# Attention of the first two samples taken together and begun behind the stage before, and the last stage's first steps run inside the tail of the stage before it

## What was changed

In stage B the first two samples share one attention step: `samples(i, lag)` gives samples 0 and 1 for the first step of each kind, with banks and tiles of their own, and one sample a step from then on. The stage now has steps 1 to 19 where it had 0 to 20, and its expert products begin in step 3. The norms of samples 0 and 1, their transposes and a part of the weight splits run behind the steps of stage A (`early`), from its step 16 on; ACT's part of the splits moves into steps 7 to 14 of stage A. W2's low part is made two blocks at a time in steps 1 and 2. `before_b` is not waited for by the computing engines; single semaphores take its place. Steps -4 to 1 of stage D run behind the last six steps of stage C, one behind each, and `before_d` is gone, with single waits in its place. Three tiles of the overlaid memory are laid out in another order.

```diff
@@ -72,16 +72,20 @@
         return ((self.i if self.i is not None else self.u) - lag) % 2
 
 
-def pipeline(eng, lag, step, lead=0):
+def pipeline(eng, lag, step, lead=0, behind=None):
 
     for i in range(-lead, B + lag):
         step(Step(i))
-
-
-def pipeline_of_two_layers(eng, lag, step, lead):
+        if behind is not None:
+            behind(i)
+
+
+def pipeline_of_two_layers(lag, step, lead, next_from, next_step):
 
     for i in range(-lead, 2 * B + lag):
         step(Step(i, layers=2))
+        if i >= next_from[0]:
+            next_step(i - next_from[0] + next_from[1])
 
...
+        SPLIT_STEPS = range(7, 15)
...
+                if s.i in SPLIT_STEPS:
+                    act.wait_ge(in_b, 32)
+                    for j in (s.i - SPLIT_STEPS[0]) * 2, (s.i - SPLIT_STEPS[0]) * 2 + 1:
+                        half_, hi = (0, w1_hi) if j < SPLIT_BLOCKS else (NW, w2_hi)
+                        k = j % SPLIT_BLOCKS * DF0
+                        nc.scalar.activation(hi[:, k:k + DF0], pw[:, half_ + k:half_ + k + DF0], ACT.Copy)\
+                            .then_inc(split_hi, 1)
...
         SCALE_B = float(D) ** -0.5
-        LAG_B = 5
+        LAG_B = 4
         W2_BEHIND, GATED_BEHIND = 3, 4
-        h_banks = [banks[k] for k in (1, 4, 5)]
+        h_banks = [banks[k] for k in (3, 4, 5)]
+        s_bank = [banks[4] if a == 1 else banks[1] for a in range(B)]
+        v_bank = [banks[5] if a == 1 else banks[2] for a in range(B)]
+        P_of = [w_b[:, 768:1280].rearrange("p (t n) -> p t n", t=NT) if a == 1 else P_b for a in range(B)]
+        PT_of = [w_b[:, 1280:1792].rearrange("p (c n) -> p c n", c=NT) if a == 1 else PT_b for a in range(B)]
+        at_of = [summed_flat[:, 3 * T:4 * T] if a == 1 else at_b for a in range(B)]
+        sums_of = [tiny_b[:, 7, :] if a == 1 else tiny_b[:, 2, :] for a in range(B)]
+        rc_of = [tiny_b[:, 4, :] if a == 1 else tiny_b[:, 3, :] for a in range(B)]
+        hT_of = [(hT if a % 4 < 2 else h2T)[:, a % 2, :] for a in range(B)]
+        own = [1 if a == 1 else 0 for a in range(B)]
         SB = signals("qk_mm qk v_mm v s_mm mx ex:2 rc p:2 pt_mm pt av at wo xp xh xl lg_mm lg:3 ex2 gt:3 "
...
 
-        def sample(i):
-
-            return i if 0 <= i < B else None
+        def samples(i, lag):
+
+
+            first = [a for a in (0, 1) if i == lag]
+            return first or [a for a in (i - lag + 1,) if lag < i and a < B]
 
         def chunk_at(i, k, behind):
 
 
-            g = (i - 4) * SLOTS_S + k - behind
+            g = (i - 3) * SLOTS_S + k - behind
             return divmod(g, CHUNKS) if 0 <= g < PAIRS * CHUNKS else (None, None)
 
         def pair_done(i):
 
-            return (i - 6) // 2 if i % 2 == 0 and 0 <= i - 6 < B else None
+            return (i - 5) // 2 if i % 2 == 1 and 0 <= i - 5 < B else None
 
         def pe_b(pe):
             def step(i):
-                n, a, o, r = sample(i), sample(i - 1), sample(i - 2), sample(i - 3)
+                norms, atts, outs, turned = (samples(i, lag) for lag in range(4))
...
-                    if k == 1 and a is not None:
+                    for a in atts if k == 1 else ():
                         pe.wait_ge(LB["h"], LB.n("h", a + 1))
-                        pe.wait_ge(SB["pt"], SB.n("pt", a))
+                        if a < 2:
+                            pe.wait_ge(SA["m"], SA.n("m", B * H0))
+                        else:
...
                             pe.wait_ge(SBP["gd"], SBP.n("gd", m * E0 + e - 1))
                         w = slice(c * 128, (c + 1) * 128)
                         product(banks[6 + e % 2][:, :], w2_hi[:, w], w2_lo[:, w], hi_b[:, c % 4, :], lo_b[:, c % 4, :],
                                 c % CH == 0, c % CH == CH - 1).then_inc(SBP["w2"], 1)
-            for i in range(B + LAG_B):
-                step(i)
+            def early(i):
+                if i == B + 2:
+                    pe.wait_ge(SA["sg"], SA.n("sg", B))
+                    for n in (0, 1):
+                        norm_transpose(pe, LB, 0, n, n, banks[0][:, n * T:(n + 1) * T])
+
+            def rest():
+                for i in range(1, B + LAG_B):
+                    step(i)
+            return early, rest
 
...
+        W1_BEHIND = (range(0, 2), range(2, 5), range(5, 8), ())
+        W2_ORDER = (0, 1, 3, 4, 5, 6, 7, 2)
+
+        def w1_rest(dve, blocks):
+
+            for j in blocks:
+                c = slice(j * DF0, (j + 1) * DF0)
+                dve.wait_ge(split_hi, j + 1)
+                nc.vector.tensor_tensor(out=w1_lo[:, c], in0=pw[:, c], in1=w1_hi[:, c].bitcast(fp32), op=ALU.subtract)\
+                    .then_inc(split_done, 1)
+
+        def w2_rest(dve, first):
+
+            for j in W2_ORDER[first:first + 2]:
+                dve.wait_ge(SA["wo"], SA.n("wo", B))
+                dve.wait_ge(split_hi, 2 * SPLIT_BLOCKS)
+                nc.vector.tensor_tensor(out=w2_lo[:, j * DF0:(j + 1) * DF0],
+                                        in0=pw[:, NW + j * DF0:NW + (j + 1) * DF0],
+                                        in1=w2_hi[:, j * DF0:(j + 1) * DF0].bitcast(fp32), op=ALU.subtract)\
+                    .then_inc(split_done, 1)
 
...
+                    if i < 3 and k in (5, 12):
+                        w2_rest(dve, 4 * (i - 1) + (0 if k == 5 else 2))
...
-                    if k == 0 and i == 4:
+                    if k == 0 and i == 3:
                         halve_weights(pool)
...
+            def early(i):
+                if i == B:
+                    dve.wait_ge(in_b, 32)
+                    nc.vector.tensor_scalar(bq_scaled, col(PACK_B, pb, "bq"), SCALE_B, None, ALU.mult)\
+                        .then_inc(prep_b, 1)
+                    dve.wait_ge(SA["x"], SA.n("x", 2))
+                    for n in (0, 1):
+                        norm_stats(dve, LB, 0, n, n, X)
+                if i == B + 1:
+                    for n in (0, 1):
+                        norm_apply(dve, LB, 0, n, n, X)
+                if i >= B + 2:
+                    w1_rest(dve, W1_BEHIND[i - B - 2])
+
+            def rest():
...
+        D_FROM = (2 * B + 1, -4)
...
-            pipeline_of_two_layers(pe, LAG_C, step, lead=2)
-
-        def act_c(act):
+            pipeline_of_two_layers(LAG_C, step, 2, D_FROM, d_step)
...
+            for b in range(2):
+                mod_rows_d(sp, b)
...
+        D_FIRST = 2 * B + LAG_C - D_FROM[0] + D_FROM[1]
...
+                if b == 0:
+                    pe.wait_ge(S["hid"], S.n("hid", 4 * B))
+                    pe.wait_ge(L2["h"], L2.n("h", 2 * B))
...
-            for i in range(0, B + LAG_D):
-                step(i)
-                for g in slots_of(i):
+            def rest():
+                for i in range(D_FIRST, B + LAG_D):
+                    step(i)
+                    for g in slots_of(i):
+                        slot(g)
+                for g in range(6, SLOTS_D + 2):
                     slot(g)
-            for g in range(6, SLOTS_D + 2):
-                slot(g)
+            return step, rest
...
-        def before_d(eng):
-            eng.wait_ge(SCX["x"], SCX.n("x", B))
-            eng.wait_ge(in_d, 32)
-            eng.wait_ge(prep_d, 2)
 
...
                     ins = nc.tensor.matmul(banks[1 + l * 2 + h][0:B, 0:3 * D], csil[:, l, :],
                                            wm[l][:, h * 3 * D:(h + 1) * 3 * D], start=True, stop=True)
             ins.then_inc(mrow_mm, 1)
-            pe_a(pe)
-            before_b(pe)
-            pe_b(pe)
+            b_early, b_rest = pe_b(pe)
+            pe_a(pe, b_early)
+            b_rest()
             before_c(pe)
-            pe_c(pe)
-            before_d(pe)
-            pe_d(pe)
+            pe.wait_ge(in_d, 32)
+            pe.wait_ge(prep_d, 2)
+            d_step, d_rest = pe_d(pe)
```

More of the change, by code:

```diff
@@ L460, in step, with act_a @@
                     ins.then_inc(SA["wo"], 1)
-            pipeline(pe, LAG_A, step)
-        def act_a(act):
+            pipeline(pe, LAG_A, step, 0, behind)
+        def act_a(act, behind):
             def step(s):
@@ L502, in step @@
                                          scale=modT[:, 1, at(b)], bias=modT[:, 0, at(b)]).then_inc(SA["hi"], 1)
-            pipeline(act, LAG_A, step)
+            pipeline(act, LAG_A, step, 0, behind)
         def modulation_rows(dve):
@@ L603, in step @@
                     modulation_rows(dve)
-            pipeline(dve, LAG_A, step)
+            pipeline(dve, LAG_A, step, 0, behind)
         def gated(dve, S, ready, b, p, half, bank):
@@ L638, in step @@
                     norm_rstd(pool, LA, 0, s.b(0), s.p(0))
-            pipeline(pool, LAG_A, step)
+            pipeline(pool, LAG_A, step, 0, behind)
         def sp_a(sp):
@@ L795, in act_b @@
         def act_b(act):
             def step(i):
-                n, a, o, r = sample(i), sample(i - 1), sample(i - 2), sample(i - 3)
-                if i == 1:
-                    split_act(act, pw[:, NW:2 * NW], w2_hi, NW, SPLIT_BLOCKS)
```

(116 more changed lines are left out.)

227 lines of the change are left out of this document (135 added, 92 removed).

## The program it belongs to

```python
# B, T, D = 16, 256, 128; mod0 and mod1: (silu(c) @ wmod), six vectors of 128 for each sample
h = layernorm(x) * (1 + ca0) + sa0
x = x + ga0 * retention(h)          # 4 heads; q, k rotated, decayed scores, normed and gated by silu(g), @ Wo
h = layernorm(x) * (1 + cb0) + sb0
# experts, all 8 computed for every token, hidden width 512:
h = h + softmax((h @ Wq + bq) @ (h @ Wk + bk).T / sqrt(128)) @ (h @ Wv + bv) @ Wo + bo
gates = softmax(h @ Wg + bg)
h = h + sum_e gates[e] * (relu(h @ W1[e] + b1[e]) @ W2[e] + b2[e])
x = x + gb0 * h
h = layernorm(x) * (1 + ca1) + sa1
z = two_layers(h)                   # each: norm, 2-head rotary attention, norm, hidden 512, swish
x = x + ga1 * z
h = layernorm(x) * (1 + cb1) + sb1
# rmsnorm, 4-head attention with one shared key/value head, rmsnorm,
# one shared and eight routed experts (top 2), swiglu of width 128:
x = x + gb1 * attention_and_experts(h)
```

## Where the time went without the edit

| | value |
|---|---|
| time, median of 3 runs | 1338.01 us (1337.31 to 1340.25) |
| the profiled execution's own time | 1338.95 us |
| its span in the trace | 1337.2 us |
| PE busy | 1199.7 us, 90% |
| DVE busy | 999.7 us, 75% |
| ACT busy | 944.3 us, 71% |
| POOL busy | 502.0 us, 38% |
| PE's share of the chain that ended last | 71% |

### Its profile

The page is one execution under the profiler, slowest core; times in us unless marked ns, Lnnn a source line. Parts: engine busy times, 40 slices in busy tenths (PEclk is TensorE's granted clock), DMA queues, the critical chain, the costliest instruction groups (busy, mean ns, idle before and its releaser), DMA issues.

```text
span 1337.2 us, 25349 instructions
## 1 busy us (share of the span) xinstructions
PE 1199.7 (90%) x7728; PEld 985.6 (74%) x7728; DVE 999.7 (75%) x2940; ACT 944.3 (71%) x2309; POOL 502.0 (38%) x669
## 2 busy tenths in 40 slices
PE   4999848999999999999588999999948999899997
PEld 2899736888888888888457778888745666778886
DVE  4788744777767767677589999999867887677675
ACT  1454344888888888888458788888836898566665
POOL 1355412232323323233544432222246661245555
PEclk7899955999999999999789999999988999999999
DMA  7000020211211212122100000000000000000000
GB/s 289 4 10 9 12 117 9 44 41 45 44 41 43 40 38 50 36 51 51 36 18 13 13 9 2 3 8 9 9 21 21 17 18 2 0 13 14 24 18 27
DMA packets 42614, 42.45 MB, mean 32 GB/s; under 512 B 4320, under 2 KB 41440, under 8 KB 42096
## 3 DMA queue, kind: packets, MB, share of 16 engines
q1 hardware_dynamic: 42480, 40.82, 11.4%
HBM read 38.48 MB, written 2.33 MB: 31 GB/s over the span
## 4 chain that ended last, share of the span: by engine, by line
PE 71%; DVE 13%; issue 7%; ACT 6%; POOL 2%; DMA 1%; POOLq 0%; DVEq 0%; ACTq 0%
PE bank L256 14%; PE bank L257 13%; PE bank L258 13%; PE bank L1133 4%; PE bank L1502 4%; PE bank L328 2%; PE bank L1066 2%; DVE w_d L1629 2%; PE bank L1078 2%; PE bank L1089 2%; PE bank L1143 1%; DVE xn L320 1%; DVE st L283 1%; PE bank L763 1%; PE bank L716 1%
## 5 line engine op out<-in xcount | busy, mean ns | idle before, releaser
L943 DVE TENSOR_TENSOR lo_b<-w_ab,hi_b 128x512 fp32r<-128x512 f32 x256 | 203.5, 797 | 119.6 <-ACT hi_b L854 117.9
L853 ACT ACTIVATE w_ab<-bank,pb 128x512 f32<-128x512 f32 x256 | 176.7, 690 | 48.6 <-PE bank L258 31.7
L963 POOL TENSOR_TENSOR summed_b<-summed_b,w_b 128x512 f32<-128x512 f32 x56 | 97.3, 1738 | 217.6 <-DVE w_b L936 217.6
L854 ACT ACTIVATE hi_b<-bank,pb 128x512 fp32r<-128x512 f32 x256 | 175.2, 685 | 0.0
L304 POOL TENSOR_TENSOR ve<-mv,epsilons 128x2 f32<-128x2 f32 x128 | 29.3, 229 | 302.5 <-DVE mv L287 302.3
L256 PE MATMUL bank<-xp_hi,w_hi 128*128 128x512 f32 x256 | 117.7, 460 | 0.0
L1840 POOL TENSOR_TENSOR w_a<-w_a 128x512 f32<-128x512 f32 x64 | 83.1, 1298 | 86.9 <-ACT w_a L1591 86.5
L256 PE MATMUL bank<-hi_b,w_hi 128*128 128x512 f32 x256 | 101.7, 397 | 0.0
L257 PE MATMUL bank<-xp_lo,w_hi 128*128 128x512 f32 x256 | 101.7, 397 | 0.0
L258 PE MATMUL bank<-xp_hi,w_lo 128*128 128x512 f32 x256 | 101.3, 396 | 0.0
L257 PE MATMUL bank<-lo_b,w_hi 128*128 128x512 f32 x256 | 100.8, 394 | 0.0
(11 more groups left out here) (254 smaller groups left out, 3561.9 us busy)
## 6 DMA issues: line engine op xcount, KB each, us to landing
G_b<-gates SPq DMA_DIRECT2D x128, 128.0 KB, 4.0
pw<-in_pw SPq DMA_DIRECT2D x1, 4096.0 KB, 14.1
gate<-modrow SPq DMA_DIRECT2D x64, 64.0 KB, 2.9
modb<-modrow SPq DMA_DIRECT2D x32, 128.0 KB, 2.9
X<-in_x SPq DMA_DIRECT2D x4, 512.0 KB, 10.9
out<-X SPq DMA_DIRECT2D x8, 256.0 KB, 2.8
pd<-in_pd SPq DMA_DIRECT2D x1, 1993.0 KB, 10.1
pa<-in_pa SPq DMA_DIRECT2D x1, 1921.5 KB, 10.4
```

What stands on the lines that cost most here:

```text
L853: nc.scalar.activation(r_b[:, g % 3, :], h_banks[g % 3][:, :], ACT.Relu, bias=bias)
L854: nc.scalar.activation(hi_b[:, c % 4, :], h_banks[g % 3][:, :], ACT.Relu, bias=bias)\
L943: nc.vector.tensor_tensor(out=lo_b[:, c % 4, :], in0=r_b[:, (m * CHUNKS + c) % 3, :], in1=hi_b[:, c % 4, :].bitcast(fp32), op=ALU.subtract)\
L963: nc.gpsimd.tensor_tensor(out=summed_b[m % 2], in0=src, in1=gated_b[:, e % 2, :], op=ALU.add).then_inc(SBP["s"], 1)
```

## On the chip

Faster: a run takes 1.4% less time than it did.

The changed kernel took 1320.63 us (median of 4 runs, 1316.42 to 1321.84), against 1339.11 us (1337.31 to 1340.25) for the kernel before: a ratio of 0.9858, 95% interval 0.9832 to 0.9884. It is 18.5 us faster where 36 us were forecast, and above the range of 1288 to 1317 us. The profiled execution took 1321.25 us, with a span of 1319.5 us (before: 1337.2 us).

What follows compares the result with a forecast made beforehand. At two seams PE was taken to wait for chains of short operations rather than be the limit; expert steps stay bound by PE. The sum was 1338 - 21 - 15 = 1302 us, range 1288 to 1317 us.

Steps and rivals of the forecast that it cites:

- the first seam: Stage A's last product to first expert product: 33 us in place of 55, less 1 us for delays, so 21 us saved.
- the merged stretch: Stage C's tail with stage D's first six steps: 37 us in place of 52, DVE some nine tenths busy.
- worst case: Inserted work ahead of stage A's and C's chains and a late weight load return all savings: about 1343 us; slower 0.03.
- the second seam: End of stage C into stage D, PE idle 13.4 us behind norms and splits: merging was to save 15 us.
- the likely case: Whole kernel: 21 us saved ahead of the experts and 15 us where C meets D, giving 1302 us; faster 0.95.

## Looking back

### Why the forecast missed, and what it had right

**The main cause.** The forecast was 1302 us: 21 us saved ahead of the first experts and 15 us at the join of the last two stages. The kernel took 1320.63 us. In the profiled executions the first seam gave 16.1 us and the second 2.5 us (the two kernels are 15.2 us apart ahead of it and 17.7 us at the end). With the last stage's steps kept out of the stage before, and all else as in the changed kernel, the time was 1320.78 us: nearly all of the 18.5 us between the medians comes from the first seam and, some 2 us of it, from the lifted barrier. Merging the stages shortened the last one's head by 13.8 us and lengthened the tail of the one before by 11.3 us.

**The step that failed: 37 us for the merged stretch, with VectorE some nine tenths busy.** The forecast added VectorE's work of both stretches, 33.2 us, and divided it by that share. The merged stretch took 48.3 us in place of 52 us, with VectorE busy 20.8 + 9.0 = 29.8 us of it, so 62%. Here neither the tail of the one pipeline nor the head of the other was bound by an engine's sum: each was one chain over all engines, and the operations put between its links delayed the links behind them. Two kernels show this without taking any work away. Their stretches count from one product at the start of the tail:
- With the split of the last stage's weights (2.7 us on VectorE) moved out of the tail, to that stage's step 3, two products of the tail came 8.4 us apart in place of 12.7 us, and the last stage's first scores 6.9 us sooner. The time was 1313.79 us.
- With TensorE's part of the last stage one step later, the last product of the tail no longer waited in the queue behind transposes whose input was not there, for which TensorE had idled 4.63 us. The first scores came 3.5 us sooner and the time was 1313.88 us.

With both, the first scores came 10.4 us sooner, which is the sum of the two. Up to the third scores the stretch fell from 67.4 to 59.2 us (70.7 us before the change), since the moved split is paid for between the second and third scores, and the time was 1312.03 us. So 11.5 of the 15 us that were forecast there can be had, with the lifted barrier, once the order in the queues is mended. The Trainium skill's page "TensorE: Matmul & The Clock Gate", section "Architectural detail: the array is 16× 32×32, not 1× 128×128", says that the queues of ScalarE and VectorE are "strict FIFO", and that TensorE's can pull weight loads ahead of matmuls in flight. The traces agree: a ready product stood 3.4 us behind transposes (its last input was made by 979.5 us, and it ran at 982.9 us). The page "Perfetto Trace Analysis" of the Trainium skill, section "Optimization Strategy", says that a kernel whose busiest engine changes over time may gain from interleaving its regimes. By the time, this case saw no gain from that until the order in the queues was mended.

**The forecast's worst case was named rightly, in part.** It said that inserted work ahead of each stage's own chain, and a late load of weights, could give the savings back at both seams; a slower kernel had 3 chances in 100. The inserted work did give most of them back at the second seam, and the likely case carried none of it there. The load of weights held nothing up: the 16.1 us at the first experts were still 16.0 us at stage C's first transposes.

**What was right, with some luck.** From stage A's last product to the first expert product 33 us were forecast, in place of 55.2 us, and 32.4 us were measured. Taking the first two samples in one step works. The parts are less close than the sum: 14.7 us for the first step where 17.3 us were put, 17.7 us from there to the experts where 15.3 us were put. TensorE was granted 0.76 of its clock in this stretch in place of 0.52, which the forecast did not count; no run shows what that is worth here.

**What was mis-sized.** The delay of stage A's tail was put at 1 us; its last product began 5.8 us later (171.48 to 177.27 us) and ended 6.7 us later, and so 16.1 us were left of the 22.8 us saved behind it. VectorE's norms and low blocks and ScalarE's hT (the first two samples' input for the next stage) stood ahead of the last sample's operations. With the hT and the first low blocks one step later, ScalarE's copy for the last sample ran at 163.88 us in place of 168.83 us, the last product came 2.5 us sooner and the experts 4.6 us sooner, and the time was 1314.64 us. The intervals (0.9794 to 0.9842, and 0.9832 to 0.9884 for the changed kernel) just overlap. The rest of the 5.8 us was not tested: the trace shows 1.5 us of norms on VectorE (157.66 us) and an output product that took 1.91 us in place of 1.06 us at a lower clock.

**The clock took part.** In the tail of stage C a group of 16 products takes 1.95 us at the full clock (2.4 GHz). It took 3.62 us where half (1.2 GHz) was granted throughout (at 982.90 us), and 3.11 us where the clock rose again within it (granted 0.60). The changed kernel was granted 0.82 from 950 to 960 us and 0.67 from 960 to 970 us, behind waits of 1.7, 1.4 and 2.0 us. The kernel with both edits was granted 1.00 and 0.83 there. So a wait that fell could give more than its own length back: 6.9 us up to the first scores for a split of 2.7 us on VectorE. The clock also moved the time where nothing was changed: behind the last stage's third scores 312.4 us passed in the changed kernel and 308.8 us in the one without the merge, with a granted clock of 0.91 and 0.98 in the same 80 us. Medians that lie 1 to 4 us apart therefore do not rank these kernels; the stretches do.

**What stays open.** How much of C's longer tail each of the last stage's norms causes was not tried alone, nor whether the later split of the weights would pay without the merge. Why the clock far behind the seam fell longer in one profiled execution than in the other is not shown, nor how much of the 6.8 us that each edit took off the median comes from there.

### What to carry to other kernels

Before merging the tail of one pipeline with the head of the next, do not add up busy times: follow the tail's chain link by link, and put each guest operation behind the host's next link in that engine's program. An engine whose guest operation waits for input should not have a ready host operation behind it; one step of lag for that engine alone brought the last stage's first scores 3.5 us sooner here. Bulk work without a deadline, such as a weight split, is better placed behind the seam, though the tail looks emptier: here it held the tail up by 6.9 us and cost 2 to 3 us at its new place.

### What the runs showed of the hardware

The granted clock fell to half in stage C's tail without a long pause of TensorE: its waits between 951 and 958 us were 1.7, 1.4 and 2.0 us, and from 957.8 us to the product at 960.85 us 0.50 was granted. Where the weight split was moved away, the next group of 16 products ran in 1.95 us, at the full clock, and only the one behind it, after a wait of 3.8 us, in 3.06 us.

Kernels with the same code in a stretch were granted different clocks in it: 0.91 and 0.98 over 80 us of the last stage, and 312.4 and 308.8 us passed from the third scores to the end.
